# Attention's preparation reordered: K split ahead of half of Q, GpSimd's token form last, unit rows ahead of the other groups' stacks

### Which function is being tuned?

```python
q = (x @ qw + qb).reshape(B, S, 16, 8).transpose(0, 2, 1, 3)
k = (x @ kw + kb).reshape(B, S, 4, 8).transpose(0, 2, 1, 3)
v = (x @ vw + vb).reshape(B, S, 4, 8).transpose(0, 2, 1, 3)
k = jnp.repeat(k, 4, axis=1)
v = jnp.repeat(v, 4, axis=1)
scores = jnp.einsum('bhqd,bhkd->bhqk', q, k) / np.sqrt(8)
attn = jax.nn.softmax(scores, axis=-1)
out = jnp.einsum('bhqk,bhkd->bhqd', attn, v)
...
src = x + out.transpose(0, 2, 1, 3).reshape(B, S, D) @ ow + ob
```

### What does the change do?

VectorE splits Q chunks 0 and 1, then K. Q chunks 2 and 3 are split by ScalarE (casts) and GpSimd (subtractions), between the first max jobs. TensorE's projections are reordered so that K's last chunk comes before Q's, and the stacks of the later Q chunks move to later max jobs. GpSimd fills the constant rows of KST after K's split; `norm_tok` now comes after its share of the Q splits. SyncE no longer issues the stacks of groups 1 to 3 ahead of the unit rows: they follow the rows of units 0, 1 and 2, and TensorE waits for them at the first max job of units 4 and 8.

```diff
--- before.py
+++ after.py
@@ -841,15 +841,26 @@
             for n in range(3):
                 for c in range(NC):
                     sp.dma_start(scr_k[n][:, cs(c)], KP[32 * c:32 * c + 32, n, :]).then_inc(s_scr, 16)
-            sp.wait_ge(s_qsp, 3 * NC)
+            sp.wait_ge(s_qsp, QSPLIT)
             for a in range(3):
                 sp.dma_start(scr_q[a], QP[:, a, :]).then_inc(s_scr, 16)
-            sp.wait_ge(s_const2, 1)
             sp.wait_ge(s_scr, 15 * 16)
-            k_rows(sp, slice(1, NKV), s_stack_rest)
-            q_rows(sp, slice(2, PAIRS), s_stack_rest)
+
+        def sp_rest(sp, u):
+
+            if u == 0:
+                sp.wait_ge(s_const2, 2)
+                k_rows(sp, slice(1, NKV), s_stack_rest)
+            if u == 1:
+                q_rows(sp, slice(2, 4), s_stack_rest)
+            if u == 2:
+                sp.wait_ge(s_stack_rest, STACKED)
+                q_rows(sp, slice(4, PAIRS), s_stack_rest)
 
         STACKED = 2 * 2 * len(TERMS) * 16
+        STACKED_ALL = 3 * 2 * len(TERMS) * 16
+        QS_AT = (0, 3, 6, 10, 14)
+        QSPLIT = QS_AT[NC]
 
         def g_sel(g, chain):
 
@@ -875,11 +886,20 @@
             v.sem_inc(s_kone, 1)
 
         def g_gqa_pre(g, chain):
+            chain.link(g.memset(VS[:, :, :, :], 0.0))
+            g.tensor_copy(identb[:, :], ident[:, :]).then_inc(s_const2, 1)
+            g.wait_ge(s_const2, 1)
+            g.wait_ge(s_ksp, 3)
             ones = KST[:, 1:, :].rearrange("p g n -> p (g n)").bitcast(F32)
             for x in range(2):
                 chain.link(g.memset(ones[64 * x + 32:64 * x + 64, :], ONES2))
-            chain.link(g.memset(VS[:, :, :, :], 0.0))
-            g.tensor_copy(identb[:, :], ident[:, :]).then_inc(s_const2, 1)
+            g.sem_inc(s_const2, 1)
+            for c in (2, 3):
+                x = yq[:, cs(c)]
+                g.wait_ge(s_qsp, QS_AT[c] + 1)
+                g.tensor_tensor(x, x, QP[:, 0, cs(c)], ALU.subtract).then_inc(s_qsp, 1)
+                g.wait_ge(s_qsp, QS_AT[c] + 3)
+                g.tensor_tensor(QP[:, 2, cs(c)], x, QP[:, 1, cs(c)], ALU.subtract).then_inc(s_qsp, 1)
 
         ONES2 = float(struct.unpack("<f", struct.pack("<I", 0x3F803F80))[0])
 
@@ -918,7 +938,7 @@
 
             what, c, jj = STK[n]
             if what == "q":
-                pe.wait_ge(s_qsp, 3 * (c + 1))
+                pe.wait_ge(s_qsp, QS_AT[c + 1])
             else:
                 pe.wait_ge(s_ksp, 3)
             if n >= 2:
@@ -948,12 +968,20 @@
             pe_turn_q(pe, 2)
             pe_qkv_g(pe, 1)
             pe_turn_q(pe, 3)
-            pe_qkv_g(pe, 2)
+            pe.wait_ge(SM["feat"], upto(1, 2))
+            pe_proj_k(pe, 2)
+            pe_proj_v(pe, 2)
+            pe.wait_ge(SM["feat"], upto(1, 3))
+            pe_proj_k(pe, 3)
+            pe_proj_q(pe, 2)
             pe_stack(pe, 0)
             pe_stack(pe, 1)
-            pe_qkv_g(pe, 3)
+            pe_proj_v(pe, 3)
+            pe_proj_q(pe, 3)
             for n in range(2, 6):
                 pe_stack(pe, n)
+
+        STACK_AT = {9: 6, 11: 7, 17: 8, 19: 9, 25: 10, 27: 11}
 
         def act_q32(a, c):
             a.wait_ge(s_b0q, c + 1)
@@ -969,17 +997,35 @@
                              bias=modc[:, 0, 3:4]).then_inc(SM["feat"], 1)
                 if c + 2 < NC:
                     norm_apply(a, SM, X, 1, c + 2)
-                if c:
+                if 0 < c < NC - 1:
                     act_q32(a, c - 1)
+            a.wait_ge(s_b0k, NC)
+            a.activation(PV[:, :], PS[:, 4, :], ACT.Identity, bias=gw["kb"][:, 0:1]).then_inc(s_k32, 1)
             a.wait_ge(s_kone, 1)
+            act_q32(a, 2)
             act_stack(a, 0)
             act_stack(a, 1)
-            a.wait_ge(s_b0k, NC)
-            a.activation(PV[:, :], PS[:, 4, :], ACT.Identity, bias=gw["kb"][:, 0:1]).then_inc(s_k32, 1)
-            act_q32(a, NC - 1)
             a.wait_ge(s_const2, 1)
-            for n in range(2, len(STK)):
+            for n in range(2, 6):
                 act_stack(a, n)
+            act_q32(a, 3)
+            act_stack(a, 6)
+            act_stack(a, 7)
+            act_split_q(a, 2)
+            act_stack(a, 8)
+            act_stack(a, 9)
+            act_split_q(a, 3)
+            act_stack(a, 10)
+            act_stack(a, 11)
+
+        def act_split_q(a, c):
+
+            x = yq[:, cs(c)]
+            a.wait_ge(s_qsp, QS_AT[c])
+            a.wait_ge(s_q32, c + 1)
+            a.activation(QP[:, 0, cs(c)], x, ACT.Copy).then_inc(s_qsp, 1)
+            a.wait_ge(s_qsp, QS_AT[c] + 2)
+            a.activation(QP[:, 1, cs(c)], x, ACT.Copy).then_inc(s_qsp, 1)
 
         yq = Y[:, :, :].rearrange("p s d -> p (s d)")
 
@@ -997,8 +1043,8 @@
             v_split(v, chain, yq[:, cs(c)], lambda a: QP[:, a, cs(c)], s_qsp, 3 * c)
 
         def v_gqa_pre(v, chain):
-            for c in range(NC - 1):
-                v_split_q(v, chain, c)
+            v_split_q(v, chain, 0)
+            v_split_q(v, chain, 1)
             v.wait_ge(s_k32, 1)
             v_split(v, chain, PV[:, :], lambda a: KP[:, a, :], s_ksp, 0)
             v.wait_ge(s_b0v, NC)
@@ -1007,7 +1053,6 @@
             v.tensor_tensor(VS[:, :, :, 0:HD], PS[:, 6, :].rearrange("p (t g c) -> p t g c", t=NT, g=NKV),
                             gw["vb"][:, :].rearrange("p (g c) -> p g c", g=NKV).unsqueeze(1).to_broadcast([P, NT, NKV, HD]),
                             ALU.add).then_inc(s_vs, 1)
-            v_split_q(v, chain, NC - 1)
 
 
         def mbank(n):
@@ -1024,6 +1069,10 @@
             if n >= 2:
                 pe.wait_ge(s_mfree, n - 1)
             if what == "max":
+                if job[2] == 0 and u == NC:
+                    pe.wait_ge(s_stack_rest, STACKED)
+                if job[2] == 0 and u == 2 * NC:
+                    pe.wait_ge(s_stack_rest, STACKED_ALL)
                 g, qc, (jj, t, kc) = u // NC, u % NC, (job[2] // (TPC * NC), job[2] // NC % TPC, job[2] % NC)
                 for x in range(2):
                     r = slice(64 * x, 64 * x + SK)
@@ -1089,6 +1138,7 @@
                             at = 2 * 2 * TPC * a + 2 * TPC * x + TPC * jj
                             sp.dma_start(QST[64 * x + SK + a:64 * x + SK + a + 1, 2 * g + jj, cs(qc)].rearrange("r (t p) -> r t p", p=P),
                                          NMP[at:at + TPC, u % 2, :]).then_inc(s_row[u % 2], 16)
+                sp_rest(sp, u)
 
         ROWS = 3 * 2 * 2 * 16
 
@@ -1112,11 +1162,10 @@
                 if n < NC:
                     pe.wait_ge(s_stkc, 3 + n)
                 pe_job(pe, job)
-                if n % 2 and 6 + n // 2 < len(STK):
-                    pe_stack(pe, 6 + n // 2)
+                if n in STACK_AT:
+                    pe_stack(pe, STACK_AT[n])
                 if n == UM - 1:
                     pe.wait_ge(s_stkc, len(STK))
-            pe.wait_ge(s_stack_rest, STACKED)
             for u in range(NU):
                 g, qc = u // NC, u % NC
                 pe.wait_ge(s_row[u % 2], ROWS * (u // 2 + 1))
```

### What does the profiler show before the change?

How to read it: one execution, slowest core, us unless ns; L and a number is a source line. 1 busy time by engine, 2 the same in 40 slices (tenths; PEclk the granted TensorE clock), 3 DMA queues, 4 the chain that set the end, 5 groups by cost and what they waited for, 6 DMA issues and landing times.

```text
span 2108.6 us, 28041 instructions
## 1 busy us (share of the span) xinstructions
PE 1734.6 (82%) x10350; PEld 790.1 (37%) x10350; DVE 1365.4 (65%) x2657; ACT 1166.9 (55%) x2124; POOL 288.5 (14%) x380
## 2 busy tenths in 40 slices
PE   5897077489999999999857966998989998499998
PEld 3897073022222222222233423444444443334443
DVE  6998868779999999999323344665655655222222
ACT  5564003078888888888952336665666665222222
POOL 3464005000000000000010011111111111111110
PEclk8999576589999999999977987999999999599999
DMA  1000001500000000000103310000000000222230
GB/s 48 1 1 1 0 1 44 70 4 2 2 2 2 2 2 2 2 2 2 32 11 63 90 38 0 16 15 1 16 16 16 16 0 1 39 41 43 60 52 28
DMA packets 76541, 41.19 MB, mean 20 GB/s; under 512 B 22032, under 2 KB 72720, under 8 KB 76416
## 3 DMA queue, kind: packets, MB, share of 16 engines
q1 hardware_dynamic: 75840, 38.75, 9.3%
q10 hardware_dynamic: 576, 0.79, 0.1%
HBM read 36.17 MB, written 3.15 MB: 19 GB/s over the span
## 4 chain that ended last, share of the span: by engine, by line
PE 53%; DVE 29%; ACT 8%; DMA 4%; issue 3%; POOL 1%; SPq 0%; DVEq 0%; ACTq 0%; POOLq 0%
DVE MX L1048 16%; PE PS L1536 6%; PE PS L1103 6%; PE PS L1542 5%; PE PS L1968 4%; PE PS L1969 4%; PE PS L1978 4%; PE PS L1130 4%; ACT tmpb L1174 3%; DMA SB<-scr_w 3%; PE PS L1487 3%; PE PS L523 3%; PE PS L1506 2%; PE PS L1378 2%; DVE MS L627 2%
## 5 line engine op out<-in xcount | busy, mean ns | idle before, releaser
L1174 ACT ACTIVATE tmpb<-PS 128x512 f32<-128x512 f32 x1024 | 554.1, 595 | 133.5 <-PE PS L1130 117.2
L1048 DVE TENSOR_REDUCE MX<-PS 128x2 f32<-128x1024 f32 x512 | 586.1, 1217 | 49.5 <-PE PS L1030 45.4
L1103 PE MATMUL PS<-tmpb,VS 128*32 128x256 f32 x4096 | 325.7, 393 | 14.1 <-ACT tmpb L1174 6.6
L1130 PE MATMUL PS<-QST,KST 59*128 59x512 bf16 x1024 | 201.0, 389 | 36.6 <-DMA QST<-NMP 17.6
L1030 PE MATMUL PS<-KST,QST 56*128 56x512 bf16 x1024 | 206.4, 402 | 22.0 <-DVE MX L1048 20.9
L2003 DVE TENSOR_TENSOR HG<-HG,PS 128x512 f32<-128x512 f32 (+1 forms) x96 | 65.9, 686 | 199.5 <-PE PS L1969 199.5
L1993 ACT ACTIVATE HG<-PS 128x512 f32<-128x512 f32 (+1 forms) x96 | 57.2, 596 | 208.0 <-PE PS L1968 208.0
L1103 PEld LDWEIGHTS PS<-tmpb,VS 128*32 128x32 f32 x4096 | 82.4, 108 | 178.1 <-issue 84.3
L1130 PEld LDWEIGHTS PS<-QST,KST 59*128 59x128 bf16 x1024 | 49.1, 93 | 259.1 <-ACT tmpb L1174 228.6
L1536 PE MATMUL PS<-X,WF 128*128 128x512 f32 x256 | 128.3, 635 | 4.2 <-ACT X L1681 4.2
L1697 ACT ACTIVATE HF<-PS,CL 128x512 f32<-128x512 f32 x128 | 88.0, 688 | 68.5 <-PE PS L1536 68.5
(11 more groups left out here) (309 smaller groups left out, 2565.7 us busy)
## 6 DMA issues: line engine op xcount, KB each, us to landing
SB<-scr_w SPq DMA_DIRECT2D x16, 1024.0 KB, 15.1
WF<-in_L_attn_Wf SPq DMA_DIRECT2D x16, 256.0 KB, 3.1
QST<-NMP SPq DMA_DIRECT2D x192, 1.0 KB
G<-in_L_ffn_w SPq DMA_DIRECT2D x16, 176.0 KB, 2.4
QST<-scr_q SPq DMA_DIRECT2D x14, 192.0 KB
W<-in_L_ffn_w SPq DMA_DIRECT2D x16, 128.0 KB, 2.1
scr_q<-tmpb SPq DMA_DIRECT2D x3, 512.0 KB, 3.6
KST<-scr_k SPq DMA_DIRECT2D x14, 96.0 KB
```

Of the source, the lines that this page charges most:

```text
L1048: r = v.tensor_reduce(MX[:, :, m // (TPC * NC), m // NC % TPC, m % NC], PS[:, b:b + 2, :], AX.X, ALU.max)
L1103: last = pe.matmul(PS[32 * j:32 * j + 32, 3, h], VS[:, kt, u // NC, :], PB[:, kt % 2, j, h], start=(kt == 0 and half == 0), stop=(kt == NT ...
L1130: pe.matmul(PS[:, (at + x) % 3, :], KST[r, g, P * kt:P * kt + P], QST[r, 2 * g + jj, cs(qc)], start=True, stop=True).then_inc(s_qk, 1)
L1174: a.activation(PB[:, kt % 2, j, :], PS[:, at % 3, :], ACT.Exp, scale=HD ** -0.5).then_inc(s_exp, 1)
```

### How fast was the old version?

| | |
|---|---|
| median of 3 runs | 2109.0 us (2104.55 to 2114.52) |
| profiled execution: time / span | 2110.31 / 2108.6 us |
| busy, whole span | TensorE 82%, VectorE 65%, ScalarE 55%, GpSimd 14% |
| last chunk's features (HT) leave ScalarE | 337.46 us |
| first Q chunk's split begins on VectorE | 333.87 us |
| K's last split ends on VectorE | 353.69 us |
| maxima of unit 0 end | 396.6 us |
| first exponentials of the unit loop | 428.19 us |
| stretch 359 to 397 us | VectorE 36.82, TensorE 26.61, ScalarE 5.41, GpSimd 0.00 us busy; DMA 106 GB/s; granted clock 0.50 |
| stretch 397 to 428 us | VectorE 13.95, TensorE 6.93, ScalarE 0.00, GpSimd 1.29 us busy; DMA 58 GB/s; granted clock 0.50 |
| stretch 467 to 506 us (inside the loop) | VectorE 36.37, TensorE 36.06, ScalarE 33.89 us busy; DMA 2 GB/s; granted clock 1.00 |

### What happened to the run time?

The edit saved 1.4% of the run time.

The changed kernel takes 2082.61 us (median of 4 runs, 2080.96 to 2083.32) where the kernel before took 2111.76 us (4 runs, 2104.55 to 2117.77). The ratio is 0.9856, with a 95% interval of 0.9831 to 0.9882: 1.4% faster.

What follows compares the result with a forecast made beforehand. A chain bounds the kernel from 334 to 428 us: VectorE's splits up to K, first maxima, unit 0's rows and their landing. First maximum 11 us earlier, rows issued 6 earlier, loop starting 23 earlier: 2086 us, range 2080 to 2096.

Steps and rivals of the forecast that it cites:

- The path that it named: Between 334 and 428 us: VectorE's splits up to K, the first maxima, unit 0's rows, and the landing of those rows.
- The queue: Ahead of the loop: unit 0's rows stand behind 4 MB of stacks; TensorE idles 17.58 us waiting for that DMA.
- K's earlier split: VectorE, before the maxima: K split by about 342 us, first maximum at about 347, 11 us earlier.
- GpSimd's lateness: Before unit 0's rows: GpSimd, the new limit, negates until near 393 us, maxima ending at about 385; rows issued from about 394.5.
- stacks that hold up later units: In the loop: rows of units 1 to 3 queue behind stack batches, about 2120 us; chance within 0.5% 0.06, slower 0.02.

### Why was the prediction right?

The forecast was 2086 us (2080 to 2096), 23 us under the kernel before; the changed kernel took 2082.61 us, 0.9856 of the kernel before (0.9831 to 0.9882). The path that it named is the one that shortened; one term of its sum was too large, and so the gain came out 6 us above the 23.

**The main cause of the gain.** Attention's unit loop starts 28.8 us earlier, counted from the first cast of Q chunk 0 (64.91 us against 93.70), and what is behind it shifts by nearly as much (spans 2108.6 and 2080.8 us). 17.8 us of that are unit 0's rows of negated maxima no longer waiting in SyncE's DMA queue behind 4 MB of stacks for other groups: from their issue to the first scores it took 26.77 us before and 8.93 us after. 11.2 us are K's split ending earlier, and with it the first maximum; 0.3 us are lost in between.

In the total time the second part is worth less than it looks. With the queue order alone the kernel took 2090.0 us, so the new split order adds 7.4 us, although the loop starts 11.0 us earlier for it. The loop itself took 641.8 us in the changed kernel and 637.7 with the queue order alone: in the first, TensorE's granted clock fell for some microseconds in two stretches (0.70 of full speed from 590 to 594 us and 0.63 from 726 to 730, means between its two levels, 0.50 and 1.00, which are 1.2 and 2.4 GHz; each after 4 us in which TensorE was busy for 2.45 and 2.64); in the second it stayed at 1.00 from 8 us after the loop's start. Why it fell there and not here is not shown.

**The queue: right, and shown both ways.** The forecast said that the rows' landing time was the queue's. With the stacks put behind the rows in the kernel before, and TensorE's wait for them moved, as it then has to be, from the loop's start to units 4 and 8, the stretch from issue to scores fell to 8.93 us, the same as in the changed kernel, and the kernel took 2090.0 us (0.9912 of the kernel before). With the stacks put ahead of the rows again in the changed kernel, the wait left where it now is, TensorE idled 49.24 us until the rows had landed, and the kernel took 2129.33 us (1.0089). So moving the wait alone brings nothing: it is the rows' place behind the stacks that holds the loop. No run sent the rows from another engine's queue, so how much is the order within one queue and how much the load on the DMA engines is not separated.

**The two parts are not independent.** The run with the stacks put ahead again shows what the forecast did not spell out. Handing Q chunks 2 and 3 to ScalarE and GpSimd makes Q's last split later (374.65 us against 356.57), so stacks that need all of Q start 15.6 us later (380.11 against 364.56). With the rows behind them the loop started 20.6 us later than before the change, in spite of a first maximum 11.2 us earlier. The new split order alone is a loss, the new queue order alone saves 17.8 us, both together save 28.8 us.

**K's earlier split: right.** The forecast put the first maximum at 347 us; it came at 347.09. Two things were shown to make it: GpSimd is quiet while VectorE splits, and the Q chunks 2 and 3 are not on VectorE. With GpSimd's token-major form of the norm (the token form) put back beside the splits, K's split ended 5.9 us later, the loop started 6.0 us later and the kernel took 2091.09 us. With the two Q chunks put back on VectorE, K's split ended 3.5 us later, the loop started 9.1 us later and the kernel took 2089.74 us; the rest of the 9.1 us is the returned chunk 3, which held up the first maximum in that kernel's order, waiting 4.51 us for ScalarE and then running beside the token form. So at the end of K's split the two account for 9.4 of the 11.0 us. A third was not tested by itself: TensorE projects K's last chunk earlier, so K is there 2.3 us sooner after the first cast (6.43 us against 8.71), and VectorE, which had waited 1.87 us for it, begins the split at once.

**The mis-sized term: GpSimd's lateness.** The forecast let GpSimd finish its share of the Q splits near 377 us, the token form and constants near 391 and the negation near 393, from operations of up to 1.72 us. They ended at 374.65, 386.66 and 388.29 us: the Q splits 2.4 us earlier, and the token form with the constants took 12.0 us instead of 14, its eight operations 1.26 us each. The 1.72 us had been read while VectorE's casts and subtractions ran beside them; now VectorE is in its maxima. The maxima ended at 385.29 us, so GpSimd was some 1 us late and not 6, and the rows were issued from 389.40 us and not from 394.5. That is 5 of the 6 us by which the loop's first scores came before the forecast (398.33 us against 404.5). The sixth lies between issue and scores, where the forecast had some 10 us and 8.93 were measured.

**The rival: stacks that hold up later units. It did not come.** The forecast's other side (about 2120 us) had the rows of units 1 to 3 stuck behind the stack batches. The three bursts of stack transfers end before the next rows are issued (429.01, 469.19, 509.65 us), and TensorE waits for no DMA in the loop, neither for rows nor for stacks.

### What carries over to other kernels?

When a tiny transfer on the critical path takes far longer to land than to issue, look at what was issued on that queue just before it; bulk transfers can move behind it if they fit into later slack, and if the wait for them moves too: here the loop then met no wait for a DMA. Before work is handed to idle engines, look at what waits for its last piece: here the hand-over pays only because the stacks that need it had left the path. And a duration read beside a busy neighbour is not the duration in the new order.

### What did the hardware show that was not expected?

Whether VectorE and GpSimd slow each other depends on the kind of operation. In the kernel before, GpSimd filled constants of KST from 331.64 to 337.17 us (memset), filled VS up to 339.20, and ran the token form from 339.59. Its timeline:

```profile
331.64 5.53 POOL L880 MEMSET KST<- 32x3072 f32 x2
...
334.61 0.69 DVE L990 TENSOR_TENSOR Y<-Y,tmpb 128x512 f32<-128x512 f32 x1
...
335.34 2.12 DVE L991 CAST tmpb<-Y 128x512 bf16<-128x512 f32 x1
...
344.73 1.63 DVE L990 TENSOR_TENSOR Y<-Y,tmpb 128x512 f32<-128x512 f32 x1
...
346.40 1.37 DVE L991 CAST tmpb<-Y 128x512 bf16<-128x512 f32 x1
```

Beside the fill a subtraction took 0.69 us, as it does with GpSimd idle, and a cast up to 2.12 instead of 0.43; beside the token form the subtraction took 1.63 us too. The token form's operations took up to 1.74 us there, and 1.26 beside the maxima of the changed kernel. The maxima took some 1.16 us each with the token form beside them (6.98 us for 6 from 378.18 us in the changed kernel) and 1.14 with GpSimd idle (22.71 us for 20 from 373.90 us in the kernel before). The Trainium skill, "SBUF — State Buffer", section "Who interferes with whom", says that VectorE and GpSimd share one pair of ports under an exclusive lock, that casts can take it, that an operation with two inputs in SBUF meets only those GpSimd operations that read SBUF, and that reductions never take it on trn2. These rows agree with each point; the maxima read their input from PSUM.

SyncE's issue of a DMA took 0.30 us at first and 2.7 to 3.1 us once some ten of the Q stacks stood behind the 14 of K (the chain with the stacks put ahead again), and the rows could not be issued before 401.10 us. In the changed kernel, where at most 14 stack DMAs are issued in a row, none of the Q stacks took more than 0.48 us. So a long queue here also delayed the engine that fills it. The Trainium skill, "DMA: Bandwidth & Descriptors", section "Queues, rings and completion order", says that on each DMA engine the descriptors of a queue are consumed in ring order. The rows' landing agrees: behind the stacks the loop had to wait for them until 32.9 us after the end of their issue (415.05 to 447.95 us), and ahead of the stacks until at most 1.4 us after it (396.94 to 398.33).
